# Rearranged engine queues in the heads' periods of a graph-attention kernel, with a part of the sums over W2 made in the last head

**Trace summary.** How to read it: one execution, slowest core, us unless ns; L and a number is a source line. 1 busy time by engine, 2 the same in 40 slices (tenths; PEclk the granted TensorE clock), 3 DMA queues, 4 the chain that set the end, 5 groups by cost and what they waited for, 6 DMA issues and landing times.

```text
span 1352.5 us, 18377 instructions
## 1 busy us (share of the span) xinstructions
PE 1220.1 (90%) x7111; PEld 804.8 (60%) x7111; DVE 871.9 (64%) x1764; ACT 608.7 (45%) x1108; POOL 161.3 (12%) x144
## 2 busy tenths in 40 slices
PE   4896777897998999899899999999998899999996
PEld 3664443454544554445488888888555666666664
DVE  7879889988877987898624761545677333333430
ACT  5669345467436743787501761001411234444441
POOL 1000000000000000000000001300012733434322
PEclk9998997998998999899999999999898999999999
DMA  8344540462145213300745103412200487667632
GB/s 197 111 139 136 167 118 3 120 176 66 38 133 165 70 35 101 101 23 17 256 147 171 62 31 88 145 44 72 104 1 12 140 253 177 176 169 182 161 64 31
DMA packets 69922, 148.87 MB, mean 110 GB/s; under 512 B 10597, under 2 KB 34661, under 8 KB 69210
## 3 DMA queue, kind: packets, MB, share of 16 engines
q1 hardware_dynamic: 63179, 130.44, 32.0%
q0 software_dynamic: 6656, 17.26, 6.7%
HBM read 115.09 MB, written 34.59 MB: 111 GB/s over the span
## 4 chain that ended last, share of the span: by engine, by line
PE 53%; DVE 22%; ACT 9%; issue 6%; DMA 4%; SPq 2%; POOL 2%; POOLq 0%; DVEq 0%; ACTq 0%
PE PS L1726 46%; DVE sb L1358 4%; PE PS L1867 3%; DVE sb L1379 3%; DVE sb L1394 2%; DVE sb L1387 2%; DVE sb L1439 2%; DVE sb L1248 2%; SPq L524 1%; DVE sb L1428 1%; ACT sb L992 1%; DVE sb L1330 1%; DVE sb L1446 1%; ACT sb L982 1%; ACT sb L1017 1%
## 5 line engine op out<-in xcount | busy, mean ns | idle before, releaser
L1726 PE MATMUL PS<-sb,sb 128*125 128x384 f16 (+8 forms) x4404 | 787.4, 339 | 45.0 <-DVE sb L1253 26.7
L1726 PEld LDWEIGHTS PS<-sb,sb 128*125 128x125 f16 (+3 forms) x4404 | 542.7, 129 | 274.8 <-issue 65.7
L1867 PE MATMUL PS<-sb,sb 125*128 125x375 f16 (+1 forms) x1440 | 267.3, 347 | 0.0
L1867 PEld LDWEIGHTS PS<-sb,sb 125*128 125x128 f16 x1440 | 141.9, 99 | 122.0 <-issue 13.9
L982 ACT ACTIVATE sb<-sb 125x375 f32<-125x375 f32 (+1 forms) x150 | 81.5, 544 | 133.8 <-DVE sb L1379 133.5
L1570 DVE SCALAR_TENSOR_TENSOR sb<-sb,sb 128x2304 f16<-128x2304 f32 x27 | 68.8, 2557 | 89.2 <-ACT sb L1103 89.2
L796 POOL TENSOR_TENSOR sb<-sb,sb 125x768 f32<-125x768 f32 x10 | 18.0, 1836 | 832.9 <-DMA sb<-in_x_dram 832.9
L1379 DVE SCALAR_TENSOR_TENSOR sb<-sb,sb,sb 125x375 f32<-125x375 f32 (+1 forms) x150 | 95.3, 636 | 8.6 <-ACT sb L976 8.5
L976 ACT ACTIVATE sb<-sb,sb 125x375 f32<-125x375 f32 (+1 forms) x150 | 93.7, 628 | 4.6 <-DMA sb<-aa_d 4.6
L1394 DVE TENSOR_TENSOR sb<-sb,sb 125x375 f16<-125x375 f32 (+1 forms) x150 | 87.7, 585 | 0.1
L1387 DVE SCALAR_TENSOR_TENSOR sb<-sb,sb 125x375 f32<-125x375 f32 (+1 forms) x150 | 87.5, 584 | 0.1
(11 more groups left out here) (188 smaller groups left out, 1077.0 us busy)
## 6 DMA issues: line engine op xcount, KB each, us to landing
sb<-in_L_ffn_w_dram SPq DMA_DIRECT2D x24, 1152.0 KB, 5.8
sb<-in_L_gnn_W_dram SPq DMA_DIRECT2D x32, 384.0 KB, 4.2
sb<-xt_d SPq DMA_DIRECT2D x30, 375.0 KB, 4.8
sb<-mask_d SPq DMA_DIRECT2D x20, 546.9 KB
sb<-h_d SPq DMA_DIRECT2D x10, 1000.0 KB, 5.5
h_d<-sb SPq DMA_DIRECT2D x16, 375.0 KB, 4.3
sb<-aa_d SPq DMA_DIRECT2D x5, 1093.8 KB
h_d<-sb SPq DMA_DIRECT2D x8, 500.0 KB, 4.5
```

What stands on the lines that cost most here:

```text
L1726: ins = M(out_, lhs(a), rhs(b), start=first and a + b == 0, stop=last and a == 1)
L1867: ins = M(PS[:, t, 0:n], hb[:, i, pa, 128 * c:128 * c + 128], P[:, i, pb, lo:lo + n], start=i == 0 and pa + pb == 0, stop=i == NT - 1 and ...
```

**Timings so far.**

| | busy us | share of the span |
|---|---|---|
| profiled execution | 1354.19 (span 1352.5) | |
| PE (TensorE matmul) | 1220.1 | 90% |
| DVE (VectorE) | 871.9 | 64% |
| ACT (ScalarE) | 608.7 | 45% |
| POOL (GpSimd) | 161.3 | 12% |
| chain that ended last | PE 53%, DVE 22%, ACT 9%, issue 6%, DMA 4% | |

**Computes.**

```python
def _gat_layer(x, src, dst, W, a_src, a_dst, bias, concat):
    h = (x @ W).reshape(N, H, C)
    al_s = jnp.einsum('nhc,hc->nh', h, a_src)
    al_d = jnp.einsum('nhc,hc->nh', h, a_dst)
    e = jax.nn.leaky_relu(al_s[src] + al_d[dst], NEG_SLOPE)
    m = jax.ops.segment_max(e, dst, num_segments=N)
    ex = jnp.exp(e - m[dst])
    alpha = ex / (jax.ops.segment_sum(ex, dst, num_segments=N)[dst] + 1e-16)
    out = jax.ops.segment_sum(h[src] * alpha[:, :, None], dst, num_segments=N)
    out = out.reshape(N, H * C) if concat else out.mean(axis=1)
    return out + bias
...
h = jax.nn.elu(_gat_layer(x, src, dst, W1, att_src1, att_dst1, b1, concat=True))
out = _gat_layer(h, src, dst, W2, att_src2, att_dst2, b2, concat=False)
...
x = x + gnn(layernorm(x))
x = x + ffn(layernorm(x))
```

**Change tried.** Fewer sums over W2 are made in head 1's projection (14 in place of 22); those of the last four chunks are made in the last head's groups 1 to 4, with their rows and the vectors a2 loaded into places that W2's split uses later. ScalarE puts a tile's score steps behind the high half of the next tile. In heads 1 and 2 the head's own score steps end in group 7 (before: 9), the first maximum of a group stands ahead of the ELU, the shift rows are copied at the end of group 6, and TensorE transposes the shifts in the middle of group 7. The last head's shift rows have a place of their own (ROW3). The last al2 stands behind chunk 11 of the second projection (before: 3).

```diff
+    A2L = at(o_w2s, [128, 2, D], F32)
+    VJL = at(o_w2s + 6144, [128, D], F32)
+    WVL = [at(o_w2s + off, [128, D], F32) for off in (9216, 12288, 25376)]
+    ROW3 = at(o_w2s + 5 * 3072, [T, 2, N], F32)
...
+        def shift_row(h):
+
+            return ROW3 if h == H - 1 else ROW
...
-                     [1, 1, 0, 0, 0, 2, 2, 2, 2, 1, 0, 0, 0, 0, 0],
-                     [1, 1, 0, 0, 0, 2, 2, 2, 2, 1, 0, 0, 0, 0, 0],
+                     [2, 3, 1, 0, 0, 2, 2, 1, 0, 0, 0, 0, 0, 0, 0],
+                     [2, 3, 1, 0, 0, 2, 2, 1, 0, 0, 0, 0, 0, 0, 0],
...
-        V2_H1 = [4, 2, 2, 2, 2, 2, 2, 2, 2, 2]
+        V2_H1 = [2, 2, 2, 2, 1, 1, 1, 1, 1, 1]
+        V2_LATE = {3: [0, 2, 2, 2, 2] + [0] * 10}
+        V2_FIRST = 3 * CH
...
-                if h:
+                if h and h != H - 1:
                     sp.wait_ge(s_p1, NT * NB * h)
                     sp.wait_ge(s_p2, NT * NB * h)
...
+            def load_v2_late(ch):
+                if ch >= V2_FIRST + 3:
+                    sp.wait_ge(s_va, 2 * (ch - 2))
+                sp.dma_start(WVL[(ch - V2_FIRST) % 3][:, :], W2[128 * ch:128 * ch + 128, :]).then_inc(v2_in(ch)[0], 16)
...
             def w2_hi(ch):
+                if ch == 5:
+                    act.wait_ge(s_p2, NT * NB * H)
...
+                if ch == 0:
+                    act.wait_ge(s_va, 2 * NCH)
...
                     for i in range(NT):
                         h_hi(h + 1, i)
-                        p_steps(h, PJ_STEPS[h][i])
+                        if i:
+                            p_steps(h, PJ_STEPS[h][i - 1])
+                    p_steps(h, PJ_STEPS[h][NT - 1])
...
-                    if h + 1 < H and g == SHIFT_AT:
-                        chain_shift_rows(h + 1)
                     if h == 0 and g == CH:
-                        v2_split()
+                        v2_split(0, V2_FIRST)
+                    if h in V2_LATE:
+                        v2_sums(V2_LATE[h][g])
+                    if h == H - 1 and g == CH + 1:
+                        v2_split(V2_FIRST, NCH)
                     p_steps(h, cur // 2)
                     if h + 1 < H:
                         p_steps(h + 1, NEXT_STEPS[h][g] // 2)
+                    wanted = MAX_STEPS[g] if h + 1 < H else 0
+                    if h and wanted:
+                        chain_max(h + 1, maxed)
+                        maxed, wanted = maxed + 1, wanted - 1
                     if c >= 0:
                         y_elu(h, b, c)
...
                     if c >= 0:
                         h1_lo(h, b, c)
+                    if h + 1 < H and g == SHIFT_AT - 1:
+                        chain_shift_rows(h + 1)
...
                 for i in range(NT):
+                    if i == NT // 2 and amid is not None:
+                        chain_shift(amid)
...
-                    if h + 1 < H and g == SHIFT_AT:
-                        chain_shift(h + 1)
-                    att(h, b, c)
+                    att(h, b, c, h + 1 if h + 1 < H and g == SHIFT_AT else None)
...
-                        if ch == 4:
+                        if ch == 12:
                             al2(NB * H - 1)
```

More of the change, by code:

```diff
@@ L142, in build @@
     assert o_y + 24576 <= o_a
+    A2L = at(o_w2s, [128, 2, D], F32)
+    VJL = at(o_w2s + 6144, [128, D], F32)
+    WVL = [at(o_w2s + off, [128, D], F32) for off in (9216, 12288, 25376)]
+    assert o_w2s + 25376 + 3072 <= o_y and 5 * 3072 + 8 * N <= 25376
+    ROW3 = at(o_w2s + 5 * 3072, [T, 2, N], F32)
+    assert o_w2s + 5 * 3072 + 8 * N <= o_y
     W2S = [at(o_w2s + 3072 * i, [128, 2, D], F16) for i in range(9)]
@@ L426, in v2_in @@
         def v2_in(ch):
-            return (s_w2g + s_wv)[ch % 5], 16 * (ch // 5 + 1)
+            if ch < V2_FIRST:
+                return (s_w2g + s_wv)[ch % 5], 16 * (ch // 5 + 1)
+            slot, use = (ch - V2_FIRST) % 3, (ch - V2_FIRST) // 3
+            return s_wv[slot], 16 * (len(range(3 + slot, V2_FIRST, 5)) * (slot < 2) + use + 1)
         def x_use(h, q):
@@ L596, in chain_shift @@
                 for r in ROWS:
-                    sp.dma_start(ROW[r, :, :].rearrange("p a n -> p (a n)"),
+                    sp.dma_start(shift_row(h)[r, :, :].rearrange("p a n -> p (a n)"),
                                  AAD[h:h + 1].rearrange("o a n -> o (a n)").to_broadcast([r.stop - r.start, 2 * N])
@@ L608, in store_h1, with load_a2_again @@
                                  ).then_inc(s_h1s[k % 2], 16)
+            def load_a2_again():
+                sp.wait_ge(s_proj, NT * H)
+                sp.wait_ge(s_hl, NT * H)
+                sp.dma_start(A2L[:, 0, :], as2.to_broadcast([128, D])).then_inc(s_a2v, 16)
+                sp.dma_start(A2L[:, 1, :], ad2.to_broadcast([128, D])).then_inc(s_a2v, 16)
+            def load_v2_late(ch):
+                if ch >= V2_FIRST + 3:
+                    sp.wait_ge(s_va, 2 * (ch - 2))
+                sp.dma_start(WVL[(ch - V2_FIRST) % 3][:, :], W2[128 * ch:128 * ch + 128, :]).then_inc(v2_in(ch)[0], 16)
             chain_row(0)
@@ L621, in _ @@
                 load_xt(1, i)
-                if i < NT - 1:
-                    load_v2(7 + i)
+                if i in (4, 6):
+                    load_v2(8 + i // 2)
             for b in range(2):
@@ L644, in _ @@
                     chain_row(h + 1)
+                    if h + 2 == H:
+                        load_a2_again()
                     for t in range(2, 5):
@@ L665, in _ @@
                             load_xt(h + 2, i)
+                    if h + 2 == H:
+                        for ch in range(V2_FIRST, V2_FIRST + 3):
+                            load_v2_late(ch)
                     store_h1(NB * h + 1)
                 else:
+                    load_v2_late(NCH - 1)
                     store_h1(NB * h - 1)
@@ L975, in p_branch @@
                     act.wait_ge(s_p6, q - NTMP + 1)
-                A(TMP[:, q % NTMP, 0:n], ROW[:, 1, lo:lo + n], ACT.Identity, bias=ALF[:, h, i:i + 1]).then_inc(s_p1, 1)
+                A(TMP[:, q % NTMP, 0:n], shift_row(h)[:, 1, lo:lo + n], ACT.Identity, bias=ALF[:, h, i:i + 1]).then_inc(s_p1, 1)
             def p_exp(h, b, i):
@@ L1035, in w2_hi @@
                 u = ch
-                act.wait_ge(s_w2g[u % 3], 16 * (u // 3 + 1 + (NCH + 4 - u % 3) // 5))
+                if ch == 0:
+                    act.wait_ge(s_va, 2 * NCH)
+                act.wait_ge(s_w2g[u % 3], 16 * (u // 3 + 1 + len(range(u % 3, V2_FIRST, 5))))
                 A(W2S[ch][:, 0, :], W2G[u % 3][:, :], ACT.Copy, scale=SW).then_inc(s_w2h, 1)
@@ L1325, in v2_sums @@
                         dve.wait_ge(*v2_in(ch))
-                    if k == 0:
-                        dve.wait_ge(s_a2v, 32)
+                    if k in (0, 2 * V2_FIRST):
+                        dve.wait_ge(s_a2v, 32 if k == 0 else 64)
                     if k:
                         dve.wait_ge(s_va, k)
-                    V.tensor_tensor_reduce(VJ[:, :], WV[ch % 5][:, :], A2R[:, a, :], SW, 0.0, ALU.mult, ALU.add,
+                    junk, row, v = (VJ, WV[ch % 5], A2R) if ch < V2_FIRST else (VJL, WVL[(ch - V2_FIRST) % 3], A2L)
+                    V.tensor_tensor_reduce(junk[:, :], row[:, :], v[:, a, :], SW, 0.0, ALU.mult, ALU.add,
                                            V2F[:, ch, a:a + 1]).then_inc(s_va, 1)
@@ L1338, in chain_row, with v2_split @@
                 V.tensor_copy(TR[0:NT, :], PS[0:NT, 5, 0:T]).then_inc(s_alc, 1)
[L1340 to L1344, removed]
+            def v2_split(a, b):
+                dve.wait_ge(s_va, 2 * b)
+                if a == 0:
+                    link(V.memset(V2S[:, :, :], 0.0))
+                link(V.tensor_copy(V2S[:, a:b, 8:10], V2F[:, a:b, :]))
+                V.tensor_tensor(V2S[:, a:b, 10:12], V2F[:, a:b, :], V2S[:, a:b, 8:10], ALU.subtract).then_inc(s_vs, 1)
             def chain_max(h, j):
@@ L1378, in p_leaky @@
                 dve.wait_ge(s_p1, q + 1)
-                V.scalar_tensor_tensor(TMP[:, q % NTMP, 0:n], ROW[:, 0, lo:lo + n], AL[:, 0, h, i:i + 1],
+                V.scalar_tensor_tensor(TMP[:, q % NTMP, 0:n], shift_row(h)[:, 0, lo:lo + n], AL[:, 0, h, i:i + 1],
                                        TMP[:, q % NTMP, 0:n], ALU.add, ALU.max).then_inc(s_p2, 1)
@@ L1487, in _ @@
                         p_steps(h + 1, NEXT_STEPS[h][g] // 2)
+                    wanted = MAX_STEPS[g] if h + 1 < H else 0
+                    if h and wanted:
+                        chain_max(h + 1, maxed)
+                        maxed, wanted = maxed + 1, wanted - 1
                     if c >= 0:
                         y_elu(h, b, c)
[L1490 to L1494, removed]
-                            chain_shift(h + 1)
+                    for j in range(maxed, maxed + wanted):
+                        chain_max(h + 1, j)
+                    maxed += wanted
+                    if wanted and maxed == NT:
+                        chain_shift(h + 1)
                     p_steps(h, cur - cur // 2)
@@ L1844, in _, with att @@
```

(6 more changed lines are left out.)

**Effect.** New time over old: 0.9752, so faster.

The changed kernel takes 1323.02 us (median of 4, 1321.71 to 1326.27), beside 1356.84 us for the kernel before (4 runs): ratio 0.9752, 95% interval 0.9716 to 0.9788. The profiled spans are 1321.1 and 1352.5 us, a difference of 31.4 us.

What follows compares the result with a forecast made beforehand. VectorE was taken to set the pace, with TensorE waiting for it around the change. The gains summed as 7.8 + 3 + 9 + 5 - 2, about 23 us, for a forecast of 1331 us, range 1319 to 1343.

Steps and rivals of the forecast that it cites:

- The mechanism forecast: Heads 1 and 2: score steps end two groups earlier, so shift rows can land before wanted; head 2's load is 7.30 us.
- the step of the forecast: Heads 1 and 2: ending the score steps two groups earlier lets the shift rows land in time; within the 9 us.
- This term: Groups of heads 1 and 2: half of PE's 8.8 us idle in head 1's groups, counted for each head, 9 us.
- The filler maximum: Heads 1 and 2: one maximum put into DVE's wait for the exponential, 1.2 us each; within the 9 us.
- 7.8 + 3 forecast: Head 1's projection: eight sums over W2 leave, 7.8 us; ScalarE's reordered queue cuts DVE's wait for the high half, 3 us.
- the step that all eight were on the chain: Head 1's projection: two sums per tile stand on the chain of waits, so removing 8 gives 0.97 us each, 7.8 us.
- 2 us lost by forecast: Last head: 7.8 us of sums put into four waits of 1.2 us, 3 us net, partly hidden by PE's lead.
- 5 forecast: Second projection: the logits' product moves behind eight more chunks of W2, against PE's 6.4 us wait for its operand; 5 us.
- The other side: Last head's sums, W2's later split and crowded first groups delay DVE more than fillers give: 1362 us; slower 0.04.

**Why the direction and the total were right, and several terms were not.**

The kernel was forecast at 1331 us, inside 1319 to 1343; it takes 1323.0, and its profiled span fell by 31.4 us where the sum of the terms was about 23. That the total lies in the range is in part luck: the heads' groups and the second projection gave 12.1 us more than their terms, head 1's projection and the last head 7.6 less, and 4.0 us came from stages for which there was no term, 2.15 of them by chance.

- **Main cause: the score steps and shift rows of heads 1 and 2.** Their groups fell from 102.07 + 89.83 to 94.84 + 79.32 us, 17.7 us. With the whole path of the rows put back (late score steps, late copies, one buffer for all heads) and all else kept, 14.8 of these are lost; with the late score steps alone 8.8.
- **The mechanism forecast held in part.** The rows were to land before they are wanted, as the steps end earlier. They still land late for DVE, which waits 2.59 us in head 2 (before 5.32). What matters in head 2 is the order in DVE's queue: before, the last low half that PE's denominator needs stood behind the next head's first score step, which waited for the rows, and PE stood 6.30 us. The Trainium skill, "DVE: scalar operands, raw-bit mode, write accounting and state across instructions", section 5, says that the DVE's queue is one in-order queue; the trace agrees, the low half ran at 561.71 us, behind the step that had waited until 560.59. In head 1 the step of the forecast failed: the rows were not what PE waited for. The head's own score steps were late, so that PE stood 2.05, 0.88 and 3.16 us for their low halves, and the late steps alone bring back all that the late path of the rows brings back there (5.71 and 5.35 us).
- **This term was mis-sized: 9 us forecast, 17.7 measured.** It counted half of PE's idle time in each of the two heads. In fact idle went from 10.90 to 7.59 us in head 1 and from 8.15 to 0 in head 2, 11.5 us; what is left in head 1 is one wait of 7.59 us for DVE at the start of head 3's projection, 2.96 us before, so part of the time won in the groups is waited for again there. And PE's busy time for as many matmuls fell from 91.17 to 87.25 and from 81.68 to 79.32, another 6.3 us, as the granted clock of these stretches rose from 0.95 and 0.96 to 0.98 and 1.00. The busy time had been taken as fixed.
- **The filler maximum**, one put ahead of the ELU in three groups of each of the two heads, was right in kind: DVE's wait for the exponential there is 5.9 us with it and 14.1 without, and without it these heads lose 4.7 us. It overlaps with the rows' path: put back singly they lose 4.7 + 14.8 = 19.5, more than the 17.7 gained.
- **Head 1's projection: 7.8 + 3 forecast, 8.2 measured.** ScalarE's reordered queue, the next tile's high half ahead of the score steps, gave 3.25 us, about the 3 forecast (tile period 7.27 us without it, 6.6 with it). The sums over W2 that left the projection gave 5.0, not 7.8: the step that all eight were on the chain failed. Two were on the first tile, and DVE stood for the fourth tile's high half in any case, for 2.21 us with all the old sums and for 6.10 without them; one was on the last tile, behind the low half that PE's first channel group waits for.
- **The last head: 2 us lost by forecast, 6.95 measured.** The price of the sums was about right: without them the last head took 82.68 us, and 84.46 to 86.05 with them and the same heads 1 and 2. What was missed is that PE comes to the last head ahead of DVE: with the sums in place but the whole path of the rows put back, it took 80.04 us. The time won in head 2 is partly waited for again, in two blocks' denominators (1.87 us, and 2.34 + 0.77 us) whose low halves DVE has not made yet.
- **The start of the second projection: 5 forecast, 8.4 measured.** PE's wait of 6.4 us for the operand of the logits' last product goes, and with it a stretch at a granted clock of 0.88 that took 2.0 us more for its matmuls. With this product put back behind chunk 3 the stretch took 27.74 us, 8.6 more.
- **The other side** (1362 us, DVE late by the sums and by the crowded first groups) did not come: PE has no wait inside the groups of heads 1 and 2 and none at the second projection's start. Its kernel of truth is the 6.95 us above.

One thing stays open: why the path of the rows and the filler overlap by 1.8 us was not isolated. Nearly all of it, 1.65 us, lies in head 1, and stages of equal code differ by up to 1.6 us between these kernels.

**What to carry to other kernels.**

In an in-order queue shared by two stages, put what the bottleneck engine needs next ahead of work that can come later, above all ahead of anything that may wait for a transfer. Late steps alone cost 8.8 us here, late transfers on top of them 6.0 more; late transfers with the early steps kept were not measured. Work put into an existing wait costs less than its duration (7.8 us of sums cost the last head 1.8 to 3.4), and work taken from such a wait gives back less (5.0 of 7.8 us in the projection). When idle time of TensorE goes, look for busy time that goes with it at a lower clock (6.3 us beside 11.5 of idle here), and when one stage is pulled ahead, look for the engine that is behind in the next.

**What the runs showed of the hardware that was not expected.**

Idle time of PE cost more than itself in these traces. In head 2 of the kernel before, after the wait of 6.30 us, two denominator matmuls of 375 columns took 0.81 us and the 90 after them 16.15 us; in the changed kernel, without the wait, the 90 took 14.56 us, and a pair behind a wait of 0.35 us took 0.49. The length of the wait does not settle it alone: a pair behind 2.34 us took 0.49 and the next one, behind 0.77 us, 0.81. The extra 0.32 us for a pair is 0.16 us a matmul. The Trainium skill, "TensorE: Matmul & The Clock Gate", part 1, gives two levels of the clock, 1.2 and 2.4 GHz; an estimate from that page, 375 columns at one level less 375 at the other, is 0.156 us, and the trace agrees: the granted clock over the slow pair (562.30 to 562.91 us) is 0.50. So the pair ran at 1.2 GHz, and the stretch's mean clock of 0.96 is a mixture of the two. In all, the busy time of PE over the span fell from 1220.1 to 1207.5 us with the same 7111 matmuls; 4.3 of these 12.6 us lie in head 1's projection (39.88 to 35.59), where DVE sets the pace and they earn nothing.
